# Layer 1's latent projections computed unfolded, layer 2's first split moved to VectorE, its stacks brought by SyncE, and the drain's value blocks in three pieces

## The chip, the core and the metric

One Trainium2 chip, one core of it. The metric is the device time of the whole program in microseconds; lower is better.

## The reference, cut to what matters

Sixteen sequences of 512 tokens of 128 features go through two layers. The change touches the mixture of experts in the first layer and the order of work in the second.

```python
xn = layernorm(x)                                # x: 16 x 512 x 128
x  = x + attn0(xn) + ffn0(xn)
# ffn0: lat = xn @ fc1.T                         # 128 -> 64
#       per token, for its 2 chosen experts e of 8, with weight s_e:
#         comb = sum_e s_e * relu2(lat @ w1[e].T) @ w2[e].T    # 64 -> 64 -> 64
#       routed = comb @ fc2.T                    # 64 -> 128
#       shared = relu2(xn @ up.T) @ down.T       # 128 -> 512 -> 128
# attn0: silu q, k, v; 0.5 * (1 + erf(q k / S + bias)), causal; times v
xn = layernorm(x)
x  = x + attn1(xn) + ffn1(xn)
# attn1: 16 heads of 8, rotary q and k, causal softmax, times v, times wo
# ffn1: 128 -> 512 with a low-rank part of the chosen one of 8 experts, relu, 512 -> 128
```

## The kernel before, in words

The code calls the layers `layer0` and `layer1`; here they keep these names. All 16 sequences pass through layer 0 first, then all through layer 1. Each engine has its own block, written out by hand, and runs a `turn` per sequence; semaphores join them. A turn of layer 0 does three stages at once: stage 0 normalises sequence s, stage 1 computes the projections of a = s - 1, stage 2 the output of b = s - 2.

**Layer 0 before.** `fc1` and `w1` are multiplied once at the start into `w1f` (128 x 512), `w2` and `fc2` into `w2f` (four blocks of 128 x 128): `folded` (L352) on TensorE, copied out by VectorE in `weights_made` (L610, L611). TensorE's `hidden` (L361) then computes eight blocks of 128 hidden units, each a 128x512 fp32 product into one of the two banks `G`: blocks 1 to 4 with `up`, 5 to 8 with `w1f`. ScalarE takes the relu of each (`relu`, L265) and squares the first four into `hs`. The gate weights are transposed (L423), copied, and spread over the rows (`spread`, L382) into the banks `BC`; VectorE multiplies them with the relu `rr` into `rw` (L561), GpSimd multiplies again with `rr` into `rh` (L218). `output` (L391) sums, for each of four tiles of 128 tokens, in the bank `Y`: 1 to 4 products of attention and `v` (L405), four of `hs` and `down` (L407), four of `rh` and `w2f` (L411). VectorE adds `Y` to the residual (L698), which is held in on-chip memory.

**Order of a turn of layer 0 on TensorE.** Transposes of the gate weights of b (L423), q/k (L431), h1, spread 0, values and gate (L443), h2, h3, spread 1, scores (L379) into `Z`, spread 2, scores, h4, spread 3, blocks 5 to 8 with a score between, output tile 0, transposes of xn of s (L488), output tiles 1 to 3.

**Layer 1 around the change.** q and k are projected (L1299, L1301), copied by ScalarE, stored with swapped pairs by SyncE (`swap_pairs`), rotated and split into three bf16 parts by GpSimd (`split`, L966 to L978). The parts of a side go to DRAM (`store_parts`, L859, which waits for the split) and come back as a stack of 48 rows with 12 loads (`load_stack`, L875, which waits for the store). SyncE issues all of these, except for the k side of the first sequence, which ScalarE issues in the next turn. TensorE then computes the scores twice: once for the row maxima (`maxima`, L1214, reduced by VectorE at L1462 to L1467) and once, transposed, for the exponentials (`scores`, L1261; ScalarE's `exponentials`, L1089). `values` multiplies `E` with `V`, four heads at a time on four column groups of the array, into `AVB` (L1278); ScalarE copies `AVB` out (`copy_values`) and stores it (`store_heads`).

**The drain.** After the last turn a hand-written loop of 47 steps does the rest: in each step a unit of maxima in two steps of three, a unit of scores, and in every fifth step a whole block of values (`all_values`). ScalarE's loop has one `exponentials` per step and copies and stores between.

Of the kernel before, what the change touches and what calls it, by code (L numbers as in the profile page):

```python
# [19 lines left out]
P = 128  # L20
# [9 lines left out]
LAT = 64  # L30
# [14 lines left out]
    ("fc1", D), ("w1", HID), ("w2", HID), ("fc2", D),  # L45
# [66 lines left out]
def layer0(nc, resid, x_d, prm0_d, cst0_d, cst, skew_d, for_layer1, lora_w):  # L112
    with ExitStack() as ctx:
# [9 lines left out]
        w1f, w2f = sb("w1f", [P, HID]), sb("w2f", [P, NC, D])  # L123
# [28 lines left out]
        first_in, fold_in, rest_in, hot_in, cst0_in, layer1_in = (sem("first_in"), sem("fold_in"), sem("rest_in"), sem("hot_in"),  # L152
# [3 lines left out]
        fold_ps, made = sem("fold_ps"), sem("made")  # L156
# [7 lines left out]
        gate_step, w3_ok = sem("gate_step"), sem("w3_ok")  # L164
        GATING = 14
# [7 lines left out]
        def value_gate(bank, tiles):  # L173
            return bank[:, 0:tiles * VG].rearrange("p (t c) -> p t c", c=VG)

# [88 lines left out]
        def _(act):  # L264
            def relu(a, g):  # L265

                act.wait_ge(hid_ps, 8 * a.i + g)
                src = G[(9 * a.par + g) % 2][:, :]
                if g <= NC:
# [4 lines left out]
                else:  # L274
# [3 lines left out]
                    nc.scalar.activation(rr[:, a.par, g - 5, :], src, ACT.Relu).then_inc(relu_ok, 1)  # L278

            def square(a, g):  # L280
                act.wait_ge(relu_ok, 8 * a.i + g)
# [10 lines left out]
            act.dma_start(prm_t[0:LAT, fold:rest], prm0_d[0:LAT, fold:rest]).then_inc(fold_in, 16)  # L292
# [5 lines left out]
            def turn(act, s, on):  # L298
# [8 lines left out]
                if on[1]:  # L307
                    act.wait_ge(qk_ps, a.i + 1)

                    if past(a.i):  # L310
                        act.wait_ge(uq_ok, a.i)
                    nc.scalar.activation(sigq[:, :], G[(9 * a.par) % 2][:, :], ACT.Sigmoid, bias=prm("bqk")
                                         ).then_inc(sigq_ok, 1)
                    relu(a, 1)
                if on[1]:
                    relu(a, 2)
# [8 lines left out]
                    nc.scalar.activation(sigv[:, :], vt[:, :], ACT.Sigmoid).then_inc(sigv_ok, 1)  # L325
                    square(a, 1)
                    square(a, 2)
                    relu(a, 3)
                    relu(a, 4)
                    square(a, 3)  # L330
                    square(a, 4)
                    for g in range(NC + 1, 2 * NC + 1):
                        relu(a, g)
# [4 lines left out]
                    nc.scalar.activation(att[:, a.par, :], wsc[:, :], ACT.Erf).then_inc(erf_ok, 1)  # L338
            over_sequences(act, turn, 2, 3)
# [3 lines left out]
        def _(pe):  # L343
# [8 lines left out]
            def folded(pe):  # L352

                pe.wait_ge(fold_in, 16)
# [1357 lines left out]
```

## Time and profile before

| | |
|---|---|
| three runs | 1208.16, 1202.41, 1195.63 us; median 1202.41 |
| profiled execution | 1206.9 us, its span 1205.1 us |
| TensorE busy | 1088.8 us (90%), mean granted clock 0.958 |
| VectorE, ScalarE, GpSimd busy | 777.4, 593.2, 504.1 us |

Layer 0 ends at about 387 us, and the first maxima of layer 1 start at 441 us. "Busy" adds up the instructions of an engine; a matmul's record holds also its way through the array, so several overlap. In the timeline, what stands in brackets is how long the engine was idle before the row, and what ended it. An fp32 product shows as two instructions.

### The profile page before, as it was taken

The numbers are of one execution on the slowest core, as the hardware profiler recorded it, in microseconds if no ns is written. First come the engines' busy times: TensorE is split into PE (matmuls) and PEld (weight loads), VectorE is DVE, ScalarE is ACT, GpSimd is POOL, SyncE is SP. The second block draws the span as 40 slices with busy tenths as digits, with TensorE's granted clock in tenths as the row PEclk, the third lists the DMA queues.
The fourth block names the chain that finished last, engine by engine and source line by source line (L and its number), as shares of the span: only waits on it lengthen the run. The fifth ranks groups of instructions, "written<-read, shape, count | busy, mean of one in ns | idle before, by whom it ended". The sixth has DMA issues, their size and how long they took to land.

```text
span 1205.1 us, 25277 instructions
## 1 busy us (share of the span) xinstructions
PE 1088.8 (90%) x10154; PEld 661.6 (55%) x10170; DVE 777.4 (65%) x1605; ACT 593.2 (49%) x821; POOL 504.1 (42%) x488
## 2 busy tenths in 40 slices
PE   7999999999996737899999999999999999999773
PEld 3667667667666414455455455555555555555341
DVE  4787787787773427676766676677676677666430
ACT  2453443443440201366656656655665665565572
POOL 2453453453442724633643643642652652651000
PEclk9999999999999758799999999999999999999897
DMA  5000000000000234225435434435435434534122
GB/s 187 18 10 10 19 10 10 18 10 10 1 2 3 65 51 85 67 73 116 111 95 125 114 96 119 116 91 121 119 93 114 120 94 112 123 97 98 57 67 72
DMA packets 83326, 87.89 MB, mean 73 GB/s; under 512 B 11545, under 2 KB 65834, under 8 KB 83082
## 3 DMA queue, kind: packets, MB, share of 16 engines
q1 hardware_dynamic: 62714, 55.38, 20.5%
q10 hardware_dynamic: 20496, 30.89, 8.2%
q8 instruction: 81, 1.33, 0.5%
q14 instruction: 35, 0.29, 0.1%
HBM read 42.66 MB, written 34.41 MB: 64 GB/s over the span
## 4 chain that ended last, share of the span: by engine, by line
PE 46%; DMA 8%; DVE 5%; POOL 3%; ACT 2%; issue 2%; ACTq 1%; SPq 0%; POOLq 0%
PE l_AVB L1278 11%; PE l_MB L1214 8%; PE l_TB L1261 4%; PE l_GB L1328 4%; PE l_X L1376 4%; DMA head_rows<-l_avs 4%; PE l_MB L1232 3%; PE l_TB L1232 3%; DVE l_negmax L1462 2%; DMA l_K<-qk_parts 1%; PE l_GB L1299 1%; PE l_GB L1301 1%; DMA qk_parts<-l_parts 1%; DVE l_negmax L1464 1%; PE l_X L1319 1%
## 5 line engine op out<-in xcount | busy, mean ns | idle before, releaser
L1089 ACT ACTIVATE l_E<-l_TB 128x1024 f32<-128x1024 f32 x297 | 304.3, 1024 | 239.6 <-PE l_TB L1232 239.6
L1462 DVE TENSOR_REDUCE l_negmax<-l_MB 128x2 f32<-128x1024 f32 x124 | 151.6, 1223 | 124.4 <-PE l_MB L1232 123.9
L1214 PE MATMUL l_MB<-l_K,l_Q 48*128 48x512 bf16 x992 | 124.0, 308 | 56.1 <-DMA l_K<-qk_parts 30.4
L1464 DVE TENSOR_REDUCE l_negmax<-l_MB 128x2 f32<-128x768 f32 x124 | 118.7, 957 | 83.7 <-PE l_MB L1232 83.7
L1278 PE MATMUL l_AVB<-l_E,l_V 128*16 128x512 f32 (+3 forms) x2048 | 153.4, 441 | 1.8 <-ACT l_E L1089 1.8
L1214 PEld LDWEIGHTS l_MB<-l_K,l_Q 48*128 48x128 bf16 x992 | 33.9, 94 | 182.4 <-issue 59.1
L990 POOL TENSOR_SCALAR l_mparts<-l_negmax 128x64 bf16<-128x64 f32 x15 | 5.8, 390 | 278.4 <-DVE l_negmax L1467 278.4
L1261 PE MATMUL l_TB<-l_Q,l_K 51*128 51x256 bf16 (+3 forms) x950 | 114.4, 297 | 2.8 <-ACT l_E L1089 2.8
L1467 DVE TENSOR_REDUCE l_negmax<-l_MB 128x4 f32<-128x1024 f32 x62 | 75.8, 1223 | 42.1 <-PE l_MB L1232 42.1
L1278 PEld LDWEIGHTS l_AVB<-l_E,l_V 128*16 128x16 f32 x2048 | 53.8, 97 | 88.4 <-issue 68.9
L1232 PE MATMUL l_MB<-l_mask_qk,l_identb 64*128 64x128 bf16 x620 | 94.7, 230 | 0.0
L218 POOL TENSOR_TENSOR l_rh<-l_rw,l_rr 128x512 f32<-128x512 f32 x64 | 81.0, 1277 | 32.4 <-DVE l_rw L561 32.4
L1232 PE MATMUL l_MB<-l_mask_qk_swap,l_ident_swap 64*128 64x128 bf16 x620 | 92.1, 231 | 0.0
L1376 PE MATMUL l_X<-params_sb,l_hid 128*128 128x128 f32 x512 | 84.4, 296 | 7.1 <-ACT l_hid L1186 5.5
L1232 PE MATMUL l_TB<-l_mask_kq,l_identb 64*128 64x64 bf16 (+1 forms) x594 | 88.8, 226 | 0.0
L1232 PE MATMUL l_TB<-l_mask_kq_swap,l_ident_swap 64*128 64x64 bf16 (+1 forms) x594 | 86.3, 226 | 0.0
L1376 PEld LDWEIGHTS l_X<-params_sb,l_hid 128*128 128x128 f32 x512 | 67.1, 195 | 20.0 <-ACT l_hid L1186 12.5
L966 POOL TENSOR_TENSOR l_rope<-l_rope,consts_sb 128x1024 f32<-128x1024 f32 x32 | 75.2, 2351 | 4.4 <-DMA l_rope<-l_rope 4.4
L1328 PE MATMUL l_GB<-l_xnT,params_sb 128*128 128x512 f32 x128 | 76.8, 686 | 0.0
L225 POOL TENSOR_SCALAR l_rstd<-l_mv 128x4 f32<-128x4 f32 x16 | 3.7, 230 | 167.3 <-DVE l_mv L626 167.3
L411 PE MATMUL Y<-l_w2f,l_rh 128*128 128x128 f32 x512 | 69.7, 280 | 4.3 <-POOL l_rh L218 3.3
L407 PE MATMUL Y<-l_params,l_hs 128*128 128x128 f32 x512 | 68.5, 277 | 0.0
(190 smaller groups left out, 2308.4 us busy)
## 6 DMA issues: line engine op xcount, KB each, us to landing
head_rows<-l_avs ACTq DMA_DIRECT2D x64, 256.0 KB, 2.7
l_Q<-qk_parts SPq DMA_DIRECT2D x192, 64.0 KB
qk_parts<-l_parts SPq DMA_DIRECT2D x31, 384.0 KB, 3.0
l_K<-qk_parts SPq DMA_DIRECT2D x180, 64.0 KB
l_rope<-l_rope SPq DMA_DIRECT2D x64, 128.0 KB, 2.1
resid<-x SPq DMA_DIRECT2D x16, 256.0 KB, 2.8
l_heads<-head_rows ACTq DMA_DIRECT2D x16, 256.0 KB, 4.1
l_normed<-recip_rows ACTq DMA_DIRECT2D x16, 256.0 KB, 3.3
```

Source lines behind the costliest of these rows:

```text
L218: nc.gpsimd.tensor_tensor(rh[:, c, :], rw[:, c % 2, :], rr[:, b.par, c, :], ALU.mult).then_inc(rh_ok, 1)
L966: tt(x, x, cst1.tile[:, 0:2 * S], ALU.mult).then_inc(rope_ok, 1)
L1089: nc.scalar.activation(E[:, buf, 1024 * n:1024 * n + 1024], banks[:, :, :].rearrange("p b c -> p (b c)"), ACT.Exp, scale=SCALE).then_inc(e ...
L1214: pe.matmul(banks[:, h % 2, lo:lo + w], Q[rows, m.par, g, qt * P:w], K[rows, m.par, g, 0:w], start=i < 2, stop=False, skip_group_check=True)
L1232: mm = pe.matmul(out, ident[lanes, :], rhs, start=False, stop=half == 1, skip_group_check=True)
L1261: pe.matmul(banks[:, h % 2, lo:lo + w], K[rows, t.par, g, kb * P:(kb + 1) * P], Q[rows, t.par, g, kb * P:S], start=i < 2, stop=False, skip ...
L1278: mm = pe.matmul(AVB[32 * h:32 * h + VW, kb * P:S], V[:, t.par, kb, 4 * q + h, :], E[:, buf, c:c + w], start=(kb == 0), stop=(kb == NT - 1))
L1328: pe.matmul(G[c % 2][:, :], prm("wi")[:, c * P:(c + 1) * P], xnT[:, :], start=True, stop=False)
L1376: mm = pe.matmul(X[:, i * P:(i + 1) * P], hid[:, c, i * P:(i + 1) * P], prm("wof")[:, c * D:(c + 1) * D], start=(c == 0), stop=(c == NC - 1))
L1462: last = red(negmax[:, m.par, 3, h:h + 2], banks[:, :, :], AX.X, ALU.max, negate=True)
L1464: red(negmax[:, m.par, 2, h:h + 2], banks[:, :, 0:384], AX.X, ALU.max, negate=True)
L1467: last = red(negmax[:, m.par, 1, 4 * j:4 * j + 4].rearrange("p (h b) -> p b h", b=2), banks[:, :, :].rearrange("p b (h n) -> p b h n", n=2 ...
```

## The change

- **Unfolded.** `w1f`, `w2f` and `folded` go. `fc1` is stored twice side by side, so that one product gives `lat` (64 rows, twice: rows 0 to 63 and 64 to 127) in a G bank; ScalarE copies it to `lat`. The hidden blocks r1 to r4 are products over 64 rows: r1 and r3 on the upper half of the array's rows, r2 and r4 on the lower, into the two G banks. At the end `w2` is applied to `rh` (four products with 64 output rows each, in alternation on the two halves of `BC[0]`); ScalarE copies the sum to `lat_out`; and four products with a doubled `fc2` finish `Y`.
- **Order.** h3 and h4 come before the second scores; of the shared products tiles 0 and 1 come before r3 (`output_opened`), tiles 2 and 3 stay in `output`; the latent sums come after tile 1, the products with `fc2` last. The parameters for it are loaded with all 128 rows, 512 KB instead of 320.
- **Layer 1.** For the first sequence VectorE runs the split, q's side at its step 4 and k's at step 7, all stages in a row. SyncE stores the k parts and loads their stack in its own turn. GpSimd's memsets of `V` and `low` wait for the first xn.
- **Drain.** Value block z is issued as kb 0, kb 1 and kb 2 with 3 in the steps 5z + 3, 5z + 4 and 5z + 5; copies, stores and loads move by one or two steps, `max_rows` comes one step earlier.

```diff
+            def latent(a):
+                act.wait_ge(hid_ps, NU * a.i + use("lat"))
+                nc.scalar.activation(lat[:, :], G[use("lat") % 2][:, :], ACT.Copy).then_inc(relu_ok, 1)
+            def latent_out(b):
+                act.wait_ge(lo_ps, b.i + 1)
+                if past(b.i):
+                    act.wait_ge(y_ps, b.i)
+                nc.scalar.activation(lat_out[:, :], BC[0][:, :], ACT.Copy).then_inc(lo_ok, 1)
...
+            def routed(a, g):
+                for i in range(2):
+                    n, c = use("r%d" % (g + i)), g + i - 1
+                    bank_free(a, n)
+                    if g == 1 and i == 0:
+                        pe.wait_ge(relu_ok, NU * a.i + use("lat"))
+                    lanes = slice(64 * i, 64 * i + 64)
+                    pe.matmul(G[n % 2][:, :], prm("w1")[lanes, c * P:(c + 1) * P], lat[lanes, :], start=True, stop=True
+                              ).then_inc(hid_ps, 1)
...
+            def latent_sums(b):
+                pe.wait_ge(rh_ok, NC * (b.i + 1))
+                pe.wait_ge(rw_ok, NC * (b.i + 1))
                 for c in range(NC):
+                    half = slice(64 * (c % 2), 64 * (c % 2) + 64)
+                    mm = pe.matmul(BC[0][half, :], prm("w2")[:, c * LAT:(c + 1) * LAT], rh[:, c, :],
+                                   start=c < 2, stop=c >= 2)
+                mm.then_inc(lo_ps, 1)
+            def routed_output(b):
+                pe.wait_ge(lo_ok, b.i + 1)
+                for t in range(NT):
+                    mm = pe.matmul(Y[:, t * P:(t + 1) * P], lat_out[:, t * P:(t + 1) * P], prm("fc2"),
+                                   start=False, stop=True, skip_group_check=True)
...
                 if on[1]:
-                    scores(a, 1, Z[1], 0)
-                    scores(a, 3, Z[1], 384)
+                    hidden(a, 3)
                     hidden(a, 4)
                 if on[2]:
                     spread(b, 3)
                 if on[1]:
-                    for g in range(NC + 1, 2 * NC + 1):
-                        hidden(a, g)
-                        if g == NC + 2:
-                            pe.wait_ge(z_ok, 3 * a.i + 1)
-                            scores(a, 2, Z[0], 0)
+                    scores(a, 1, Z[1], 0)
+                    scores(a, 3, Z[1], 384)
+                    routed(a, 1)
+                if on[2]:
+                    output_opened(b)
+                if on[1]:
+                    pe.wait_ge(z_ok, 3 * a.i + 1)
+                    scores(a, 2, Z[0], 0)
+                    routed(a, 3)
...
+                    if t == 1 and on[2]:
+                        latent_sums(b)
+                if on[2]:
+                    routed_output(b)
...
                     load_stack(sp, a, 0)
-                    if a.i:
-                        store_parts(sp, a, 1)
-                        load_stack(sp, a, 1)
+                    store_parts(sp, a, 1)
+                    load_stack(sp, a, 1)
...
             def constants_made(pool):
+                pool.wait_ge(xn_ok, 1)
...
-                    if k in SPLIT_AT and on[1]:
-                        split(a, *SPLIT_AT[k])
+                    if k in SPLIT_AT and on[1] and a.i:
+                        split(pool, nc.gpsimd, a, *SPLIT_AT[k])
...
+                    if k in (4, 7) and on[1] and a.i == 0:
+                        for stage in range(4):
+                            split(dve, nc.vector, a, (4, 7).index(k), stage)
...
-                    if i == 4:
+                    if i == 3:
                         max_rows(LAST.back(1))
...
                     if i % UN == 3:
-                        all_values(i // UN)
-                all_values(9)
+                        some_values(i // UN, (0,))
+                    if i % UN == 4:
+                        some_values(i // UN, (1,))
+                    if i % UN == 0 and i:
+                        some_values(i // UN - 1, (2, 3))
+                some_values(9, (0, 1, 2, 3))
```

## Rows read from the trace of the kernel before

**Rows 1.** The page: busy tenths and clock tenths in 40 slices of 30.1 us.
```profile
PE   7999999999996737899999999999999999999773
PEclk9999999999999758799999999999999999999897
```

**Rows 2.** Busy us in one stretch: PE, PEld, DVE, ACT, POOL, then clock, DMA share, GB/s.
```profile
180.00:240.00 60.00, 59.26 (x365) 44.39 (x367) 43.99 (x127) 23.97 (x45) 22.76 (x23) 1.00 0.05 14
```

**Rows 3.** Timeline of TensorE in layer 0: start, us, engine, line, operation, count.
```profile
32.31 0.40 PE L423 MATMUL BC<-l_identb,l_w 128*128 128x128 bf16 x4 [1.51 <-DVE l_w L553]
...
212.05 0.39 PE L423 MATMUL BC<-l_identb,l_w 128*128 128x128 bf16 x4
...
220.33 1.88 PE L375 MATMUL G<-l_xnT,l_w1f 128*128 128x512 f32 x4
222.04 0.59 PE L379 MATMUL Z<-l_qT,l_kT 128*128 128x256 f32 x2
...
225.97 1.16 PE L411 MATMUL Y<-l_w2f,l_rh 128*128 128x128 f32 x8 [0.39 <-POOL l_rh L218]
226.97 0.60 PE L488 MATMUL X<-consts_sb,l_xn 128*128 128x128 f32 x4
...
228.74 1.06 PE L411 MATMUL Y<-l_w2f,l_rh 128*128 128x128 f32 x8
229.64 0.83 PE L405 MATMUL Y<-l_v,l_att 128*128 128x128 f32 x6
...
368.66 0.39 PE L423 MATMUL BC<-l_identb,l_w 128*128 128x128 bf16 x4
```

**Rows 4.** Timeline: TensorE's first product of maxima.
```profile
441.13 0.61 PE L1214 MATMUL l_MB<-l_K,l_Q 48*128 48x512 bf16 x2 [23.14 <-DMA l_K<-qk_parts]
```

**Rows 5.** Chain of work in the drain: first and seventh value block.
```profile
1130.81 2.28 PE l_AVB L1278 x32
...
1177.71 2.28 PE l_AVB L1278 x32
```

**Rows 6.** Timeline of TensorE in layer 1: fp32 products on parts of the array.
```profile
606.04 2.35 PE L1278 MATMUL l_AVB<-l_E,l_V 128*16 128x512 f32 x32
...
677.12 1.02 PE L1333 MATMUL l_GB<-l_lowT,lora_w 64*128 64x512 f32 x4
678.28 0.39 PE L1214 MATMUL l_MB<-l_K,l_Q 48*128 48x384 bf16 x4
```

**Rows 7.** Timeline of the turn of rows 3: VectorE's last xn pair, ScalarE's erf.
```profile
225.89 0.59 DVE L584 TENSOR_SCALAR l_xn<-resid,l_mv,l_rstd 128x128 f32<-128x128 f32 x2
...
227.98 1.27 ACT L338 ACTIVATE l_att<-l_wsc 128x1280 f32<-128x1280 f32 x1 [2.88 <-DVE l_wsc L573]
```

**Rows 8.** Timeline of the first turn (VectorE) and the last (TensorE) of layer 0.
```profile
21.37 0.56 DVE L646 TENSOR_TENSOR l_vt<-X,l_params 128x384 f32<-128x384 f32 x1 [3.25 <-PE BC L443]
...
376.00 1.16 PE L411 MATMUL Y<-l_w2f,l_rh 128*128 128x128 f32 x8 [2.93 <-POOL l_rh L218]
...
377.59 1.92 PE L407 MATMUL Y<-l_params,l_hs 128*128 128x128 f32 x8
```

**Rows 9.** Timeline between the layers: xn on VectorE, the split of q on GpSimd.
```profile
390.72 3.65 DVE L1585 TENSOR_SCALAR l_xn<-resid,l_mv,l_rstd 128x128 f32<-128x128 f32 x4 [1.55 <-POOL l_rstd L1037]
...
401.73 2.35 POOL L966 TENSOR_TENSOR l_rope<-l_rope,consts_sb 128x1024 f32<-128x1024 f32 x1 [2.50 <-DMA l_rope<-l_rope]
...
409.07 1.18 POOL L978 TENSOR_TENSOR l_parts<-l_rest,l_parts 128x512 bf16<-128x512 f32 x1
```

**Rows 10.** Groups by line, 140 to 280 us: busy us and mean ns of one.
```profile
L561 DVE TENSOR_TENSOR l_rw<-l_rr,BC 128x512 f32<-128x512 f32 x24 | 16.4, 683 | 5.8 <-PE BC L388 5.3 <-issue 0.2
```

**Rows 11.** Chain of work between the layers: the store of k's parts.
```profile
418.82 9.48 DMA qk_parts<-l_parts
```

**Rows 12.** The columns of rows 2 while k's stack is loaded.
```profile
432.00:434.00 2.00, 0.00 (x0) 0.00 (x0) 0.00 (x0) 0.00 (x0) 0.00 (x0) 0.50 0.57 70
```

**Rows 13.** The page's groups: the exponentials.
```profile
L1089 ACT ACTIVATE l_E<-l_TB 128x1024 f32<-128x1024 f32 x297 | 304.3, 1024 | 239.6 <-PE l_TB L1232 239.6
```

More of the change, by code:

```diff
@@ new lines, in hidden, with latent @@
+            def hidden(a, g):
+                n = use("h%d" % g)
+                bank_free(a, n)
+                pe.matmul(G[n % 2][:, :], prm("up")[:, (g - 1) * P:g * P], xnT[:, a.par, :], start=True, stop=True
+                          ).then_inc(hid_ps, 1)
+            def latent(a):
+                n = use("lat")
+                bank_free(a, n)
+                if a.i == 0:
+                    pe.wait_ge(latent_in, 16)
+                pe.matmul(G[n % 2][:, :], prm("fc1"), xnT[:, a.par, :], start=True, stop=True).then_inc(hid_ps, 1)
@@ L408, in output @@
-                if t == 0:
-                    pe.wait_ge(rh_ok, NC * (b.i + 1))
-                for c in range(NC):
-                    mm = pe.matmul(out, rh[:, c, q], w2f[:, c, :], start=False, stop=(c == NC - 1))
-                if t == NT - 1:
-                    mm.then_inc(y_ps, 1)
+                    pe.matmul(Y[:, t * P:(t + 1) * P], att[:, b.par, lo:lo + P], v[:, b.par, kb, :], start=False, stop=False,
+                              skip_group_check=True)
+                if t >= 2:
+                    shared(b, t)
@@ L446, in turn @@
                     hidden(a, 2)
-                    hidden(a, 3)
+                    latent(a)
                 if on[2]:
@@ L875, in load_stack, with split @@
                     eng.dma_start(stack[lo:lo + DH, a.par, :, :], rows).then_inc(stack_in[side], 16)
+        def split(eng, ops, a, side, stage):
+            r0, r1, part = rope[:, side, 0, :], rope[:, side, 1, :], lambda k: parts[:, side, k, :]
+            ch, tt = part_chain, ops.tensor_tensor
+            if stage == 0:
+                if side == 0:
+                    ch.begin(eng, a)
+                eng.wait_ge(swap_in[side], 32 * (a.i + 1))
+                x = rope[:, side, :, :].rearrange("p c n -> p (c n)")
+                tt(x, x, cst1.tile[:, 0:2 * S], ALU.mult).then_inc(rope_ok, 1)
+            if stage == 1:
+                eng.wait_ge(rope_ok, 2 * a.i + side + 1)
+                if past(16 * a.i):
+                    eng.wait_ge(parts_out[side], 16 * a.i)
+                if a.i == 1 and side == 0:
+                    eng.wait_ge(part_chain.sem, part_chain.steps)
+                tt(part(0), r0, r1, ALU.add)
+                ch.step(tt(rest[:, 0, :], r0, r1, ALU.add))
+            if stage == 2:
+                tt(part(1), rest[:, 0, :], part(0), ALU.subtract)
+                ch.step(tt(rest[:, 1, :], rest[:, 0, :], part(0), ALU.subtract))
+            if stage == 3:
+                ch.last(tt(part(2), rest[:, 1, :], part(1), ALU.subtract))
+                if side == 1:
+                    ch.end()
         block = ctx.enter_context(nc.Block())
```

173 lines of the change are left out of this document (76 added, 97 removed).

## The prediction

> **What bounds the kernel now.** I read the page's slices first [rows 1]. The reader is to see three stretches. In the first 13 slices (layer 0 of the code, "layer 1" of the title) TensorE is at 9 tenths or more at full clock. In slices 14 to 17 it falls to 6, 7, 3 and 7 tenths, and its clock to 5 tenths. From slice 18 it is full again until the last three slices, where it thins out. Then I read the stretches: 59.26 of 60 us are TensorE's in mid layer 0, and VectorE has 43.99 [rows 2]. So layer 0 is paid for in matmul columns. Sixteen sequences pass through it, and the turn from one set of transposes to the next lasts (368.66 - 32.31) / 15 = 22.42 us [rows 3].
>
> Then the timeline of one turn. Two products of 128x512 in fp32 start at 220.33 and what follows starts at 222.04: 0.86 us for each, which I call a unit [rows 3]. Four products of 128x128 take 0.90 (228.74 to 229.64), the same price per column. Eight of the units per turn are the routed branch: four into the hidden banks (L375 with w1f), and 16 small products with w2f (L411). One stall of 0.39 us shows, before the first L411, for GpSimd [rows 3].
>
> Last the chain of work, for the two thin stretches. Between the layers it runs through GpSimd's split, a store, a load and 23.14 us of idle TensorE [rows 4]. At the end it alternates between value blocks, exponentials and maxima [rows 5].
>
> **Layer 0: the latent projections.** Removed per sequence: 8 units, four hidden ones at 1.71 a pair and about 0.1 lost between (3.5), four sets of L411 (3 x 0.90 + 1.00), and some 0.5 around the stall before the first of them: 7.7 us [rows 3]. Added: lat (one unit, 0.86); r1 to r4 as two pairs on 64 lanes; the four latent sums as two pairs on 64 output partitions; and fc2 as four small products (0.90). All hangs on whether the pairs overlap. The trace has both kinds in fp32. L1333 is two products of 64x512 on the two halves of the rows: all four instructions are over 1.02 us after the start, and the next work starts 1.16 after it, where two products in turn would need 1.72 [rows 6]. L1278 puts four heads on four column groups: a block has 4 x 1280 columns, 8.6 us at the unit's price if one followed another, and all 32 instructions are over 2.35 us after the start [rows 6]. I take overlap for both: each row pair 1.0, both column pairs together 1.9. Added: 0.86 + 2.0 + 1.9 + 0.9 = 5.7. By TensorE alone a turn would lose 2.0 us.
>
> The bound from both sides: with two separate products for each row pair the gain shrinks by 1.4, and for the column pairs by another 1.5. The Trainium skill (TensorEngine Tiling (Array Packing), Key Properties) speaks against such switches: a change of tiling mode drains the engine. By it every pair pays at its borders; the 1.16 against 0.86 of L1333 agrees, and my 1.0 and 1.9 hold no more than that.
>
> Now the order, since a shorter queue meets other engines. Counted from the turn's transposes (212.05), TensorE in the new order does qk, h1, values, h2, lat, scores, h3, h4, scores, r1/r2, two tiles of the shared products, a score, r3/r4 and one block: at the prices above it reaches the transposes of the next xn after 13.6 us. VectorE finishes that xn at 225.89 + 0.59 = 226.48, 14.4 after the start [rows 7], and nothing in its own chain is moved. So TensorE waits 0.8 us there; this is what is late next. From 14.5 on: transposes 0.43, one tile 0.45, latent sums 1.9, 7 blocks of 128 (1.56), 8 blocks (1.78), fc2 0.9: 21.5. So a turn falls from 22.42 to about 21.4 (in other turns VectorE is up to 0.3 earlier): 1.0 us. The two new ScalarE copies (0.6 each, as a 128x512 copy out of PSUM) are hidden. The one of lat_out comes after erf, which ends at 229.25, 17.2 after the start [rows 7], and fc2 wants it at 20.6. The one of lat is in front of squares and relus; r2 wants the relu of h4 at about 9.1 and gets it at 8.9. That cover is thin: without it up to 0.6 a turn, partly inside the 0.8. Fifteen turns x 1.0 = **15 us**, ends 3 (row pairs in turn, which uses up the 0.8) and 29 (VectorE not late).
>
> First turn: folded() goes, which is 3.7 us of TensorE at half clock. VectorE sat idle 3.25 before vt for the value product queued behind it [rows 8]. The new params piece is 512 KB instead of 320, which may hold up the second x a little. **3 us**, ends 0 and 4. Last turn: after GpSimd's last product (idle 2.93 before 376.00 [rows 8]) there were 37 blocks of 128, and there will be 19 and the latent sums: 37 x 0.223 - 19 x 0.223 - 1.9 = 2.1, and some of it at half clock: **2.5 us**, ends 0 and 4.
>
> **Between the layers.** Three parts lie on one chain. First, GpSimd's memsets wait for xn_ok. The four normalising instructions took 3.65 us beside the memset of V [rows 9]; in layer 0 a pair takes 0.59 [rows 7], so four take 1.2: -2.4. The Trainium skill (GPSIMD Engine Reference, Specifications) says that GpSimd's SBUF interfaces are shared with VectorE; this row agrees, though its instruction has one SBUF tensor. Second, the split. GpSimd has q's side from 401.73 to 409.07 + 1.18 = 410.25, 8.5 us [rows 9]. On VectorE a 128x512 tensor_tensor takes 0.683 [rows 10]; the 128x1024 one lies between that and twice that, 1.37, and I take 1.22, since a part of each instruction is fixed. One side is 1.22 + 5 x 0.68 + waits = 4.8: -3.7 more. Behind it on VectorE waits top1 (until 406 instead of 403.5), which the feed-forward of this sequence needs; TensorE is then idle for 23 us anyway, which hides 2.5. Third, k's side. Its parts are ready at about 411 instead of 418.8, and SyncE issues the store right after q's 12 loads. Before, it took 9.48 us to land [rows 11], beside the q loads and four swaps. A stack runs at about 70 GB/s [rows 12], so 768 KB take 11 us. q's parts are stored at 404.1 and about 3 us later the loads begin, to end at 418 or 419; the store on the same queue lands behind them, about 421 instead of 428.3. SyncE is blocked meanwhile, and the swaps of the second sequence queued behind it come behind k's loads too, at about 436. GpSimd does not miss them: in front of its split of them is an rstd that waits for VectorE, and VectorE for the first maxima. So the first maxima start at 441.13 - 7.3 [rows 4]: **7.3 us**, ends 2 (only xn's part) and 11 (the store overtakes the q loads).
>
> **The drain.** Value blocks started at 1130.81 and, as the seventh, at 1177.71: six intervals, 7.8 us each [rows 5]. Each holds five exponentials (1.024 [rows 13]) and a copy of 0.6, so ScalarE needs 5.7, about 6.3 with its hand-overs. It starves while a block of 2.28 us stands in TensorE's queue, and so does VectorE's chain of maxima. In pieces of 0.9, 0.7 and 0.7 a block fits in the waits for the row maxima. I take 6.8 an interval: 6 x 1.0 = **6 us**. The earlier max_rows may shorten the wait for the rows of LAST-1. Ends 0 and 11. The tail after the last block is as before.
>
> **Sum.** 15 + 3 + 2.5 + 7.3 + 6 = 33.8. The profiled execution took 1206.9 (span 1205.1), so 1173.1. The median of the three runs shown is 4.5 below it: 1168.6, say **1169**.
>
> **Rivals.** (a) TensorE stays the bound of the turn because VectorE's xn comes earlier with it, or clock and store come out well: 2.0 a turn is 15 us more, about 1155. For it: VectorE idles before it adds Y; against: its chain to xn starts with the turn. (b) One step fails alone: row pairs run in turn (12 us less, 1181), or the transition and drain give nothing (13 less, 1182). For it: r2 has a wait of its own between the two products, which L1333 has not. (c) Both kinds of pairs run in turn: a turn takes 22.4 - 7.7 + 0.86 + 3.44 + 3.44 + 0.9 = 23.3, +14 us in layer 0, against 18 gained elsewhere: about 1198, no change. Against: [rows 6]. (d) Slower: the new stall before xn's transposes drops the clock. After 2.93 us of idle before 376.00 a set of four blocks took 1.92 where it takes 1.06 [rows 3, 8], and the next likewise: 1.7 us. At such a stall each turn costs about 2.1 + 1.7 more than I have, so 1169 + 15 x 3.8 = 1226. It decides from a stall near 3 us; the present 0.4 to 0.8 leaves the slices at 9 [rows 1].
>
> **How the numbers follow.** Forecast 0.60, (a) 0.12, (b) 0.18, (c) 0.06, (d) 0.04. About 1% is what a measurement of this kernel can tell from no change: below 1190.4 counts as faster, above 1214.4 as slower. Forecast, (a) and (b) are faster: 0.90; (c) 0.06; (d) 0.04. The range takes in (a) and (b), from 1153 to 1190.
>
> **What would show it.** Layer 0: the interval between sets of wT transposes near 21.4, a wait of TensorE for xn at L488, r2 starting with r1 and not 0.86 later; wrong if the interval is 22 or more. Between the layers: xn in 1.2, VectorE's split in 4.8, TensorE idle some 16 us before the first l_MB product instead of 23.14. Drain: value pieces, intervals under 7, ScalarE's waits for TB and GB shorter. I would be wrong above all if pairs split by waits do not overlap.

## The result and the profile after

| | before | after |
|---|---|---|
| median | 1201.81 us (4 runs) | 1163.57 us (4 runs, 1155.0 to 1168.35) |
| ratio | | 0.968, 95% interval 0.9635 to 0.9724 |
| profiled execution, its span | 1206.9, 1205.1 us | 1168.35, 1166.5 us |
| TensorE busy, mean granted clock | 1088.8 us, 0.958 | 1071.1 us, 0.964 |

The predicted median was 1169, and 1173.1 for the profiled execution. The span fell by 38.6 us. The marks that cut it up are VectorE's first instruction of layer 1, the first `l_MB` product of the first and of the second sequence, the last `add_ffn`, and the last value block:

| stretch | before | after | gain |
|---|---|---|---|
| layer 0, to VectorE's first memset of layer 1 | 387.54 | 367.86 | 19.7 |
| from there to the first maxima | 53.59 | 45.88 | 7.7 |
| to the maxima of the second sequence | 41.81 | 38.07 | 3.7 |
| to the last `add_ffn` | 623.46 | 625.81 | -2.4 |
| to the last value block | 77.51 | 67.22 | 10.3 |
| the tail | 21.2 | 21.7 | -0.5 |

Three of the six are what the change was made of; the other three have to be told apart from noise first. The page, against [rows 1]:

```profile
PE   6999999999996676999999999999999999999883
PEclk9999999999998778999999999998999999999997
```

A slice is now 29.2 us. After the first slice TensorE still has 9 tenths through layer 0, the trough is slices 13 to 16 as 6, 6, 7, 6 with a clock no lower than 7 tenths in it, and the last slices are fuller than the 7, 7, 3 of before. (In [rows 1] too the 6, 7, 3 and 7 are slices 13 to 16; the prediction counted them as 14 to 17.)

**A turn of layer 0.** The timeline of TensorE, against [rows 3]:

```profile
181.79 0.39 PE L479 MATMUL BC<-l_identb,l_w 128*128 128x128 bf16 x4
...
190.06 1.03 PE L411 MATMUL Z<-l_qT,l_kT 128*128 128x384 f32 x4
191.02 1.13 PE L406 MATMUL G<-l_lat,l_params 64*128 64x512 f32 x4
192.08 2.05 PE L427 MATMUL Y<-l_params,l_hs 128*128 128x128 f32 x16
193.97 0.60 PE L411 MATMUL Z<-l_qT,l_kT 128*128 128x256 f32 x2
194.49 1.13 PE L406 MATMUL G<-l_lat,l_params 64*128 64x512 f32 x4
195.55 0.49 PE L447 MATMUL Y<-l_v,l_att 128*128 128x128 f32 x2
195.98 0.66 PE L545 MATMUL X<-consts_sb,l_xn 128*128 128x128 f32 x4
196.47 0.61 PE L447 MATMUL Y<-l_v,l_att 128*128 128x128 f32 x4
197.01 1.94 PE L458 MATMUL BC<-l_rh,l_params 128*64 128x512 f32 x8
198.88 0.94 PE L447 MATMUL Y<-l_v,l_att 128*128 128x128 f32 x6
199.65 1.06 PE L427 MATMUL Y<-l_params,l_hs 128*128 128x128 f32 x8
...
203.23 0.39 PE L479 MATMUL BC<-l_identb,l_w 128*128 128x128 bf16 x4
```

This turn is 203.23 - 181.79 = 21.44 us; over all fifteen the mean is 21.53, as the first takes 23.38. Read the starts, not the durations. A row pair (L406, r1 and r2) costs 192.08 - 191.02 = 1.06, where two units would be 1.72. Both column pairs (L458) cost 198.88 - 197.01 = 1.87, where four units would be 3.44. VectorE's and ScalarE's rows of the same turn:

```profile
195.33 0.59 DVE L645 TENSOR_SCALAR l_xn<-resid,l_mv,l_rstd 128x128 f32<-128x128 f32 x2
```
```profile
190.04 0.60 ACT L281 ACTIVATE l_hr<-G 128x512 f32<-128x512 f32 x1 [0.26 <-PE G L388]
...
199.00 0.60 ACT L297 ACTIVATE l_lat_out<-BC 128x512 f32<-128x512 f32 x1 [0.30 <-PE BC L458]
```

xn is ready at 195.92, 0.06 before TensorE's transposes of it start. The relu of h4 ends at 190.64 and r2's pair starts at 191.02; `lat_out` is ready at 199.60 and wanted at 202.3. So both new copies are hidden.

**Between the layers.** The chain of work, in order of time:

```profile
371.04 1.13 DVE l_xn L1653 x4
...
379.45 1.24 DVE l_rope L945
380.70 1.64 DVE l_parts L954
...
385.03 2.56 DMA qk_parts<-l_parts
...
391.75 8.26 DMA qk_parts<-l_parts
400.03 0.26 SPq L933
...
403.82 9.78 DMA l_K<-qk_parts
```

xn takes 1.13 where it took 3.65 [rows 9]. q's split runs from 379.45 to 385.01, 5.6 us instead of 8.5. k's parts are stored at 391.75 and SyncE starts their loads at 400.03; the data are there at 413.7. From the start of layer 1, k's store is issued 23.9 us later; before it was 418.82 - 387.54 = 31.3 [rows 11]. That is 7.4 us, nearly all of the 7.7. The issue of this store repeats well (31.2 in s5, which has the code of before here). What comes behind it does not: with one and the same code between the layers the first maxima come after 43.9 to 46.9 us in ten executions, and after 53.59 and 50.90 in the two with that of before. So the gain up to the maxima is known only to a few us.

**The drain.** The timeline of TensorE shows the pieces; the chain's last block is whole:

```profile
1097.69 1.05 PE L1338 MATMUL l_AVB<-l_E,l_V 128*16 128x512 f32 x8
1100.43 0.84 PE L1338 MATMUL l_AVB<-l_E,l_V 128*16 128x384 f32 x8
1102.08 0.84 PE L1338 MATMUL l_AVB<-l_E,l_V 128*16 128x256 f32 x16
```
```profile
1139.12 1.05 PE l_AVB L1338 x8
...
1144.84 2.38 PE l_AVB L1338 x32
```

Blocks three and nine of ten start at 1097.69 and 1139.12: six intervals of 6.9 us, where [rows 5] has 7.8. (The rows that [rows 5] and the prediction call the first and the seventh block are the third and the ninth of the drain.)

### The profile page after: what moved, and what is told of

It is laid out like the page before. It is cut to its first block, busy times and chain, and to the rows that moved or that the text cites. A ratio compares the mean times of both kernels' runs of the same rounds, so it can differ in the third digit from the quotient of the medians.

```text
span 1166.5 us, 24903 instructions
## 1 busy us (share of the span) xinstructions
PE 1071.1 (92%) x9936; PEld 614.8 (53%) x9936; DVE 781.5 (67%) x1615; ACT 612.7 (53%) x853; POOL 489.8 (42%) x476
## 3 DMA queue, kind: packets, MB, share of 16 engines
q1 hardware_dynamic: 63978, 56.56, 21.4%
## 4 chain that ended last, share of the span: by engine, by line
PE 47%; DMA 8%; DVE 6%; issue 2%; POOL 2%; ACT 2%; ACTq 1%; SPq 1%; POOLq 0%; DVEq 0%
PE l_AVB L1338 11%; PE l_MB L1274 8%; PE l_TB L1321 4%; PE l_X L1436 4%; PE l_GB L1388 4%; DMA head_rows<-l_avs 4%; PE l_MB L1292 3%; PE l_TB L1292 3%; DVE l_negmax L1527 2%; DVE l_negmax L1529 2%; DMA qk_parts<-l_parts 1%; PE l_GB L1359 1%; PE l_GB L1361 1%; PE l_X L1379 1%; DMA l_K<-qk_parts 1%
## 5 line engine op out<-in xcount | busy, mean ns | idle before, releaser
L1436 PEld LDWEIGHTS l_X<-params_sb,l_hid 128*128 128x128 f32 x512 | 66.9, 195 | 21.3 <-ACT l_hid L1246 13.8
L945 POOL TENSOR_TENSOR l_rope<-l_rope,consts_sb 128x1024 f32<-128x1024 f32 x30 | 70.5, 2351 | 3.1 <-DMA l_rope<-l_rope 3.1
L388 PE MATMUL G<-l_xnT,l_params 128*128 128x512 f32 x128 | 65.3, 613 | 2.0 <-DVE l_uq L694 2.0
L427 PEld LDWEIGHTS Y<-l_params,l_hs 128*128 128x128 f32 x512 | 61.0, 191 | 11.4 <-issue 10.6
```

The source lines that it names most:

```text
L945: tt(x, x, cst1.tile[:, 0:2 * S], ALU.mult).then_inc(rope_ok, 1)
L1436: mm = pe.matmul(X[:, i * P:(i + 1) * P], hid[:, c, i * P:(i + 1) * P], prm("wof")[:, c * D:(c + 1) * D], start=(c == 0), stop=(c == NC - 1))
```

## Experiments

Each is the changed kernel with one edit, unless it says otherwise. The table holds, for every profiled execution: the mean turn of layer 0, the end of layer 0, and then the stretches of the table above. The ratio is to the kernel before in the same set of runs.

| kernel | ratio (95%) | median | turn | layer 0 | to 1st maxima | to 2nd | to `add_ffn` | to last block |
|---|---|---|---|---|---|---|---|---|
| before | | 1201.81 | 22.42 | 387.54 | 53.59 | 41.81 | 623.5 | 77.5 |
| after | 0.968 (0.9635-0.9724) | 1163.57 | 21.53 | 367.86 | 45.88 | 38.07 | 625.8 | 67.2 |
| s1 after, again | 0.9713 (0.9664-0.9761) | 1167.27 | 21.56 | 366.67 | 46.91 | 41.21 | 622.0 | 65.9 |
| s2 row pairs in turn | 0.988 (0.9854-0.9906) | 1188.7 | 23.00 | 389.93 | 44.43 | 41.74 | 626.5 | 65.9 |
| s3 column pairs in turn | 0.9935 (0.9903-0.9967) | 1198.26 | 23.41 | 396.35 | 43.94 | 40.66 | 627.1 | 67.3 |
| s4 xn early | 0.9675 (0.964-0.9709) | 1163.47 | 21.29 | 362.56 | 46.32 | 40.11 | 622.0 | 65.8 |
| s5 before + layer 0's part | 0.9805 (0.9748-0.9862) | 1180.53 | 21.43 | 364.70 | 50.90 | 41.02 | 617.7 | 77.0 |
| s6 drain of before | 0.9756 (0.9706-0.9805) | 1175.88 | 21.55 | 367.0 | 46.19 | 38.86 | 628.5 | 77.0 |
| s7 whole blocks | 0.9777 (0.973-0.9823) | 1177.78 | 21.43 | 364.86 | 44.76 | 39.36 | 631.0 | 74.0 |
| s8 `max_rows` late | 0.9718 (0.967-0.9766) | 1170.39 | 21.53 | 367.62 | 46.64 | 39.53 | 622.9 | 67.9 |
| s9 split on GpSimd | 0.9675 (0.9624-0.9725) | 1164.55 | 21.56 | 366.81 | 48.87 | 38.43 | 621.2 | 65.9 |
| s10 memsets early | 0.974 (0.9686-0.9793) | 1172.89 | 21.43 | 366.16 | 46.30 | 40.11 | 628.6 | 67.3 |
| s11 after, five rounds | 0.9671 (0.9621-0.9721) | 1162.73 | 21.43 | 364.70 | 44.98 | 36.98 | 624.2 | 67.4 |
| s12 xn early, five rounds | 0.9651 (0.961-0.9692) | 1161.4 | 21.29 | 364.60 | 46.71 | 39.99 | 621.6 | 65.9 |

### s1: the changed kernel once more

> The changed kernel once more, beside the three that follow. Every theory: ratio to the kernel before 0.968, turn of layer 0 (from one set of transposes of the gate weights to the next) 21.5 us, first maxima of layer 1 45.9 us after VectorE's first instruction of it. What it tells apart is the 3.7 us that the second sequence's k stack gained in the first profile: if they are the change's, its loads again land about 5.4 us after the last of them is issued; if they are the state of the transfers in one execution, about 9 us is as likely.

It gives the noise of each stretch. The way to the second sequence's maxima is 41.21 us here, 38.07 in the first profile and 36.98 in a third (s11), in one and the same kernel. The last of the loads of its k stack landed 5.37 us after its issue in the first profile and 6.56 here, between the two values that were expected. So the 3.7 us of the first table are not shown to be the change's. The stretch to the last `add_ffn` goes from 617.7 to 631.0 over the executions: 625.8 to 631.0 in the four whose clock line has a single 8 between slices 18 and 36 (slice 28 in the first profile), 617.7 to 627.1 in the ten without. What repeats is the turn and the drain. In the nine profiles whose layer 0 is that of the change the mean turn is 21.43 to 21.56, and that spread is the first turn alone: it takes 21.9 us where the granted clock is 1.00 from 28 to 60 us, and 23.4 to 23.9 where it is 0.95. The thirteen behind it take 21.37 to 21.45 in all nine.

### s2 and s3: do the halves of the array really work at once?

```diff
-                    lanes = slice(64 * i, 64 * i + 64)
+                    lanes = slice(0, 64)
```

> Both products of a routed pair work on rows 0 to 63, so they can't overlap. Theory (they overlap in the changed kernel and TensorE bounds the turn): each pair costs 0.8 us more, a turn 1.6 less what the wait for xn gives back (0.1 to 0.2): 22.9 to 23.1 instead of 21.5, 22 us in all, ratio about 0.986. Rival (VectorE's xn bounds the middle of the turn): the first 0.8 disappear and the turn is 22.3, about 12 us in all, ratio 0.978. Rival (the pairs never overlapped): no difference.

```diff
-                    half = slice(64 * (c % 2), 64 * (c % 2) + 64)
+                    half = slice(0, 64)
...
-                                   start=c < 2, stop=c >= 2)
+                                   start=c == 0, stop=c == NC - 1)
...
-                    mm = pe.matmul(Y[:, t * P:(t + 1) * P], lat_out[:, t * P:(t + 1) * P], prm("fc2"),
+                    mm = pe.matmul(Y[:, t * P:(t + 1) * P], lat_out[0:LAT, t * P:(t + 1) * P], prm("fc2")[0:LAT],
```

> All four latent sums go to partitions 0 to 63 and so follow one another; the copy of the sum and the products with fc2 use 64 rows. Theory (column pairs overlap): 4 x 0.86 = 3.4 us in the place of 1.87, +1.6 a turn, less 0.1 to 0.3 for borders that go or come with fc2 on 64 rows: turn 22.9 to 23.1, 22 us in all, ratio 0.986. Rival (they never overlapped): no difference.

The row pair of s2 and the column sums of s3, each with the row that follows:

```profile
200.58 1.98 PE L406 MATMUL G<-l_lat,l_params 64*128 64x512 f32 x4
202.49 2.05 PE L427 MATMUL Y<-l_params,l_hs 128*128 128x128 f32 x16
```
```profile
207.69 3.65 PE L458 MATMUL BC<-l_rh,l_params 128*64 128x512 f32 x8
211.26 0.94 PE L447 MATMUL Y<-l_v,l_att 128*128 128x128 f32 x6
...
213.82 1.06 PE L427 MATMUL Y<-l_params,l_hs 128*128 128x128 f32 x8
214.81 1.16 PE L465 MATMUL Y<-l_params,l_lat_out 64*128 64x128 f32 x8
215.90 0.40 PE L479 MATMUL BC<-l_identb,l_w 128*128 128x128 bf16 x4
```

On one half of the rows the pair takes 1.91 instead of 1.06, on one half of the columns the four take 3.57 instead of 1.87: 0.85 and 1.70 more, each a unit of 0.86 per product that no longer shares its time. The mean turn grew by 1.47 and by 1.9, the steady one from 21.43 to 22.97 and 23.41. In s2 that is 1.54 and not 1.70, as the wait for xn (0.16, see s4) goes with it. In s3 it is more than the 22.9 to 23.1 expected, and the total 31 us instead of 22. The last rows of s3 show where 0.3 of that comes from: its `fc2` products run on 64 rows, and they take 1.09 (215.90 - 214.81) and the eight before them 0.99 (214.81 - 213.82), where each set takes 0.89 on 128 rows. So both overlaps are shown, in fp32, and also where the second product has a wait of its own in front that is already satisfied. Either one lost costs about what layer 0 brought, or more: s3 ends within 1% of the kernel before.

### s4 and s12: was VectorE's xn late?

```diff
-                    normalise(s, x, (0, 1))
+                    normalise(s, x, (0, 1, 2, 3))
```

The later call for tiles 2 and 3 is dropped, so all four are normalised early. s12 is the same kernel in five rounds, beside s11, the changed kernel in five.

> VectorE normalises all four tiles of xn before the last spread product and the second scores, so xn is ready about 2 us earlier in the turn, and the last product with the gate weights 0.6 later. Theory (TensorE bounds the turn, the wait for xn is 0.2 us or less): turn 21.3 to 21.5, 0 to 3 us in all, ratio 0.965 to 0.969. Rival (VectorE bounds it, as the prediction had it): 0.8 a turn, 20.7, 12 us in all, ratio 0.958.

> The changed kernel once more, in five rounds, as the measure for the next one: 0.966 to 0.972; turn of layer 0 21.5 us.

> The changed kernel with all four tiles of xn normalised first, in five rounds. Theory (TensorE waited about 0.2 us a turn for xn): turn 21.3 us and 3 to 4 us less in all, ratio 0.003 under that of the changed kernel in the same call. Rival (what the first look showed was the state of one execution): the same ratio and the same turn.

```profile
212.65 0.49 PE L447 MATMUL Y<-l_v,l_att 128*128 128x128 f32 x2
212.97 0.60 PE L545 MATMUL X<-consts_sb,l_xn 128*128 128x128 f32 x4
```

The two products before the transposes take 0.32 instead of 0.43. The mean turn is 21.29 in both profiles; the steady ones take 21.27 or 21.28, against 21.43 in the nine others: 0.16 each. So the wait was there and was no more than 0.1 to 0.2, not 0.8; without it a turn is 21.3, not 20.4. In the whole time that is about 2.4 us by the turns. The medians of s11 and s12 are 1.3 apart and their intervals overlap, so a gain of s12 over the change is not resolved.

### s5: layer 0's part alone, on the kernel before

The edit is the diff's part in layer 0, put into the kernel before: `lat`, `lat_out`, the new order and the larger load; layer 1 and the drain are those of before.

> Only the first layer's part of the change on the kernel before; layer 1 and the drain as before. Theory (the parts add up): layer 0 ends 19 to 20 us earlier, the first maxima follow 53.6 us after VectorE's first instruction of layer 1 as before, the drain is as long as before: ratio about 0.983 to 0.985. Rival (part of what layer 0 gives is lost again in the transition, because the chain there waits for transfers that don't come earlier): under 15 us, ratio above 0.988.

Median 1180.53 against 1206.71 of the kernel before beside it. Layer 0 ends at 364.70, 22.8 earlier in these two executions, more than the 19 to 20 expected; in the first profile of the changed kernel the granted clock is 0.94 up to 28 us and 0.95 from there to 60, here and in the kernel before it is 1.00. The ratio, 0.9805, is lower than the 0.983 to 0.985 expected too; the profiled execution also gains 5.8 us in the stretch to the last `add_ffn`, whose instructions are those of before. Two more things are worth seeing. Its drain, which is that of before, takes 77.0, as before. And its way to the first maxima, whose instructions are those of before, takes 50.90 instead of 53.59:

```profile
395.92 8.30 DMA qk_parts<-l_parts
...
408.32 7.15 DMA l_K<-qk_parts
```

Up to the store of k it is 31.2 us in both (395.92 - 364.70, and 31.3 before); the store took 8.30 instead of 9.48 [rows 11], and the stack 7.15 where the kernel before needed 8.59. So the transfers alone vary by 2.6 us, and the split is better judged by the instructions up to the store.

### s6, s7 and s8: what in the drain paid

s6 puts back the whole drain of before, ScalarE's copies and stores too:

```diff
-                    if i > 6 and (i - 7) % UN == 0:
-                        store_heads(*quad_left((i - 7) // UN))
+                    if i > 5 and (i - 6) % UN == 0:
+                        store_heads(*quad_left((i - 6) // UN))
...
-                    if i > 5 and (i - 6) % UN == 0:
-                        copy_values(*quad_left((i - 6) // UN))
+                    if i >= 5 and i % UN == 0:
+                        copy_values(*quad_left(i // UN - 1))
...
+                        all_values(i // UN)
+                all_values(9)
```

s7 keeps the new drain, with whole blocks:

```diff
-                        some_values(i // UN, (0,))
-                    if i % UN == 4:
-                        some_values(i // UN, (1,))
-                    if i % UN == 0 and i:
-                        some_values(i // UN - 1, (2, 3))
+                        some_values(i // UN, (0, 1, 2, 3))
```

s8 only moves `max_rows` and its copy back by a step:

```diff
-                    if i == 4:
+                    if i == 5:
...
-                    if i == 3:
+                    if i == 4:
```

> The changed kernel with the whole drain of the kernel before (whole value blocks, max_rows in step 4, copies, stores and loads in their old steps). Theory: the drain is worth about 10 us, which is the difference of the two profiles between the last feed-forward sum and the last value block (77.5 against 67.2): 1174 us, ratio 0.977. Rival (the prediction's size, 6 us, and the rest came by chance): 1170, ratio 0.973.

> The changed kernel, but each value block is issued whole in step 5z + 3 as before; copies and stores keep the new, later steps, max_rows the new, earlier one. Theory (a whole block of 2.3 us starves ScalarE and the chain of maxima): as slow as the old drain or slower, +8 to +11 us, about 1173. Rival (the gain is from max_rows one step earlier): within 3 us of the changed kernel.

> The changed kernel with max_rows of LAST-1 again in step 4 and its copy in step 5, pieces kept. Theory (the pieces make the gain): 0 to 2 us slower, the wait for the rows 2 to 4 us as before. Rival (max_rows makes it): 4 us or more slower.

From the last `add_ffn` to the last block: 77.0, 74.0, 67.9, against 65.9 to 67.4 in the changed kernel. So the pieces are worth some 7 us of the 10 (s7 was expected 8 to 11 slower) and the early `max_rows` 0 to 2. Who stopped waiting is seen in the groups by line, ScalarE, over the whole drain: first s6 (1080 to 1157 us), then s7 (1080 to 1154), then the changed kernel (1077 to 1145):

```profile
L1152 ACT ACTIVATE l_E<-l_TB 128x1024 f32<-128x1024 f32 x24 | 24.6, 1024 | 10.5 <-PE l_TB L1291 10.5
L1152 ACT ACTIVATE l_E<-l_GB 128x1024 f32<-128x1024 f32 x23 | 23.6, 1025 | 16.4 <-PE l_GB L1291 16.4
```
```profile
L1152 ACT ACTIVATE l_E<-l_TB 128x1024 f32<-128x1024 f32 x24 | 24.6, 1023 | 11.1 <-PE l_TB L1292 11.1
L1152 ACT ACTIVATE l_E<-l_GB 128x1024 f32<-128x1024 f32 x23 | 23.6, 1025 | 12.6 <-PE l_GB L1292 12.3 <-issue 0.3
```
```profile
L1152 ACT ACTIVATE l_E<-l_TB 128x1024 f32<-128x1024 f32 x24 | 24.6, 1024 | 7.4 <-PE l_TB L1292 7.3
L1152 ACT ACTIVATE l_E<-l_GB 128x1024 f32<-128x1024 f32 x23 | 23.5, 1023 | 8.7 <-PE l_GB L1292 8.7
```

The same 47 exponentials; before them ScalarE was idle 26.9 us in s6, 23.7 in s7 and 16.1 in the changed kernel. The 7.6 us between the last two are the pieces. The granted clock over these stretches is 0.97 in both, so they are queueing.

The 3 us between s6 and s7 are less clear. They hold the later copies, stores and loads, the early `max_rows` and one output product two steps later, all at once; and the clock is 0.93 in s6 against 0.97 in s7, which by an estimate (77 x 0.07 less 74 x 0.03) can be worth up to 3.2 us. Which of these brings them is not shown. Each of the three kernels has one profile here, and the totals don't resolve it either: their intervals overlap, and s7's median is 1.9 us above that of s6.

### s9 and s10: the parts between the layers

s9 gives the split of the first sequence back to GpSimd; SyncE still brings both stacks, and the memsets still wait for xn. s10 lets the memsets of `V` and `low` run early again.

```diff
-                    if k in SPLIT_AT and on[1] and a.i:
+                    if k in SPLIT_AT and on[1]:
```
```diff
-                pool.wait_ge(xn_ok, 1)
```

> The changed kernel with the first sequence's split back on GpSimd in its eight steps; SyncE still brings both stacks and the memsets still wait for xn. Theory (the split is 3.7 us of the q side's chain and 7 us of the k side's): the q parts are ready 3.6 us later, the k parts 7 us later, and since k's store then lies behind the end of the q loads and not within them, the first maxima come 3.5 to 5 us later than in the changed kernel (50 after VectorE's first instruction instead of 46 to 47); ratio about 0.974. Rival (the loads set it, the split is hidden): under 1.5 us later.

> The changed kernel, but GpSimd's memsets of V and low don't wait for the first xn. Theory (they hold up VectorE's normalising): the four instructions take 3.65 us again and not 1.1, everything up to the first maxima is 2.4 us later; ratio 0.971. Rival (the casts of VectorE, which the memsets now hold up, cost as much on the changed kernel): within 1 us.

SyncE's queue in s9:

```profile
387.15 0.39 SPq L917 DMA_DIRECT2D qk_parts<-l_parts  x1
390.06 4.10 SPq L933 DMA_DIRECT2D l_Q<-qk_parts  x12
395.61 0.38 SPq L917 DMA_DIRECT2D qk_parts<-l_parts  x1
402.19 4.10 SPq L933 DMA_DIRECT2D l_K<-qk_parts  x12
```

q's parts are stored 20.3 us after the start of layer 1 (17.2 in the changed kernel), k's 28.8 after it (23.9). The first maxima start after 48.87, against 45.88, 46.91 and 44.98 in three executions of the changed kernel (43.9 to 46.9 in all ten with its code there): the split's move is worth 2 to 4 us (expected 3.5 to 5), less than the 4.9 by which k's store was late. In the total it does not show: 1164.55 against 1162.73 for the changed kernel beside it (s11), with intervals that overlap. The reason is in the queue: here the store took 6.6 us to land, in the changed kernel 8.3. In every kernel with SyncE's queue the loads of k start 12.1 to 13.8 us after the first load of q. By that time q's twelve loads are over; a k store that is ready earlier lands behind them all the same.

In s10 the overlap of GpSimd's memset and VectorE's xn comes back, and another goes away:

```profile
369.34 3.65 DVE L1652 TENSOR_SCALAR l_xn<-resid,l_mv,l_rstd 128x128 f32<-128x128 f32 x4 [1.55 <-POOL l_rstd L1099]
...
381.54 0.69 DVE L954 TENSOR_TENSOR l_parts<-l_rope 128x512 bf16<-128x512 f32 x1
```

xn is 3.65 again, 2.5 longer, but the first instruction of the split is 0.69 and not 1.64. q's parts are stored 18.8 us after the start, 1.6 later than in the changed kernel, and the first maxima start after 46.30, inside the spread of the changed kernel. So the wait on the memset buys 1.6 us at the q store and less than the spread at the maxima. The total is another matter: the median is 1172.89, and that of the changed kernel beside it (s11) 1162.73, with intervals of the ratio that just overlap. Of the 10.2 us between their profiled executions 4.4 lie in the stretch to the last `add_ffn` and 3.1 in that to the second sequence's maxima, where the same code varies as much (s1), 1.3 are between the layers and 1.5 in layer 0. So these 10 us are not shown to be the memsets', and not shown to be chance.

## Why the prediction came out as it did

**What bounds the kernel, and the forecast.** TensorE's columns in layer 0, the chain in the trough, the queue in the drain: all three readings held. 1169 was predicted and 1163.57 measured, in the range of 1153 to 1190. In the profiled execution the difference is 1173.1 - 1168.35 = 4.8, and goes by stretch as 4.3 for the drain, 3.7 for the second sequence's stack (noise, by s1) and 0.4 between the layers, less 0.8 in layer 0, 2.4 in the stretch to the last `add_ffn` and 0.5 in the tail. Several terms missed, in both directions.

**Layer 0, the turn: the result held, two steps behind it did not.** Predicted 21.4, measured 21.44 in the steady turn. The overlap, on which the step hung, is as taken (1.06 for 1.0, 1.87 for 1.9). But "by TensorE alone a turn would lose 2.0", to 20.4, is wrong: s4 has no wait for xn and its turn is 21.29. The 0.9 in between is, but for 0.1 in the pairs, in two places.

- Removed were 7.5 and not 7.7 us: the turn of [rows 3] that was read has a stall of 0.39 for GpSimd and lasts 22.72, longer than the mean of 22.42, so the stall was counted against a mean that holds less of it.
- The missing term: the products beside a change of the array's shape take longer. In the turn shown above the scores in front of r1 take 0.96 (191.02 - 190.06) where the same ones took 0.87 in the trace of before, the sixteen shared products behind the pair 1.89 where two times 0.89 is 1.79, the scores before r3 0.52 for 0.45, the two products behind r4 0.32 for 0.22 (s4, without the wait), and around the latent sums 0.54 for 0.45 and 0.77 for 0.67. Six borders, about 0.55 us a turn, 8 us in all. That a border costs what stands ahead of it is shown by s3, where `fc2` went to 64 rows: the eight unchanged products ahead take 0.10 more. The transposes behind it take 0.23 where they took 0.22, and the 64-row products themselves 0.20 more. So what makes the 0.1 behind the pairs is not shown; the weight loads, shown at the end, are a candidate.

The Trainium skill (TensorEngine Tiling (Array Packing), Key Properties) says that changing the tiling mode drains the engine. The trace agrees, with about 0.1 at each side of a pair, and the pair at 1.06 instead of 0.86. The prediction weighed that rule inside the pair and left it out at the neighbours.

The other step, "TensorE waits 0.8 us" for xn, is off the opposite way: TensorE comes 0.5 later (14.1 after the turn's start instead of 13.6), VectorE 0.3 earlier, and what is left is 0.1 to 0.2. The two misses cancel. Rival (a), 2.0 a turn and 1155, rested on the first of them: s4 takes the wait away and finds 0.16 of its 1.0.

**First and last turn.** 3 and 2.5 us were predicted. The first set of transposes came at 29.80 instead of 32.31, 2.5 us, of which 0.8 was there when TensorE reached its first transposes of xn (at 9.00 and not 9.83), ahead of anything the change touches on it (8.8 to 9.3 in all the other executions but one, 10.94 in s2). With the clock at 1.00 up to there the first set comes at 28.1 to 28.6, 3.7 to 4.2 us earlier, more than the 3 of the sum. The last turn went from 17.5 to 13.8, 3.8 us; the term was too small, for GpSimd's product is waited for 1.65 us and no longer 2.93, and the products behind it are no longer at half clock. The timeline of TensorE:

```profile
360.09 1.94 PE L458 MATMUL BC<-l_rh,l_params 128*64 128x512 f32 x8 [1.65 <-POOL l_rh L226]
...
362.73 1.06 PE L427 MATMUL Y<-l_params,l_hs 128*128 128x128 f32 x8
```

The same eight products took 1.92 in [rows 8]. Layer 0 as a whole: 20.5 predicted, 19.7 measured in the two profiles: 2.5 at the start, 13.4 for the fifteen turns (22.42 - 21.53 is 0.89, not the steady 1.0, as the first turn is 23.38 and not 22.70; the clock from 30 to 60 us is 0.94 and was 1.00), 3.8 at the end. So the 20.5 against 19.7 is in part luck: where the clock is 1.00 all through this stretch layer 0 ends at 364.70 to 364.86 (s5, s7, s11), 22.7 to 22.8 earlier than in the one profile of before. What the sum had too small is then the first turn by about 1 and the last by 1.3.

**Between the layers.** 7.3 predicted, 7.7 measured, 7.4 of it up to k's store. That the rest is only 0.3 is partly chance, as the transfers vary by more. By its steps: xn at 1.13 was as said (1.2). The split was to take 4.8 and takes 5.6; 0.95 of that is one instruction beside GpSimd's residual add, which the prediction did not look for:

```profile
379.69 2.10 POOL L1109 TENSOR_TENSOR resid<-resid,params_sb 128x512 f32<-128x512 f32 x1
```

The k store landing behind the q loads was right in kind: 8.26 us, against 2.56 for the same store into an empty queue. K's loads then took 9.78 to land where 8.59 stood before. TensorE's idle time before the first maxima, forecast as 16, is 11.09: the feed-forward of the first sequence now starts later (top1 behind the split) and fills more of it; in s9, where top1 comes early again, the idle time is 22.55. The cover of 2.5 us held. s9 shows that of the sum the split itself is 2 to 4.

**The drain.** 6 predicted, 10.3 measured. The mechanism was right, ScalarE starved behind a whole block (s6, s7). The size was not, and this is the term of the sum that was mis-sized most: an interval was taken as 1.0 shorter and counted six times. From the third block to the ninth it was 0.9 shorter, 5.5 us in six. But the drain has ten blocks. The two intervals before those fell from 10.8 us each (1109.21, 1119.86, 1130.81 in the chain of before) to 8.2 (1081.38, 1088.93, 1097.69), 5.3 us more, and they were left out of the sum. There the clock has a part: it is 0.86 over the first 25 us of the drain before (and in s5 and s6), 0.92 or 1.00 over the first 21 in the ten profiles with the pieces. One block of before took 4.40 us where the others take 2.28, at a granted clock of 0.50 (1.2 GHz):

```profile
1119.86 4.40 PE l_AVB L1278 x32
```

By an estimate (25 x 0.14 less 21 x 0.08) that can be up to 1.8 of the 5.3 us; whether the longer waits brought the clock down is not shown. "The earlier max_rows may shorten the wait" was a hedge; s8 gives it 0 to 2.

**Rivals.** (b) a step that brings nothing: none was found. (c) both kinds of pairs in turn was priced too low: it says a turn of 23.3 and 1198, but s2 adds 1.47 and s3 1.9 to 21.5, which makes 24.9 (0.3 of it s3's `fc2` on 64 rows) and, at 1167.3 for the changed kernel beside them, some 1213 to 1217, an estimate, as no run has both. It would have been slower than before, and not the same; the 12 us in (b) for the row pairs alone are 21 in s2, for the 0.8 that were to be used up first were not there. (d) a stall that drops the clock: layer 0 from 180 to 240 us has 59.92 us of TensorE at 1.00:

```profile
180.00:240.00 60.00, 59.92 (x322) 37.50 (x322) 48.18 (x130) 30.93 (x58) 28.63 (x27) 1.00 0.05 14
```

## What to carry to other kernels

When two independent half-array products can sit next to each other in the queue, they run for little more than the price of one (1.06 us where one takes 0.86), also with a satisfied wait between them; put them together and in as few places as possible, since the work beside each change of shape took 0.1 us longer as well. A long block in the queue of the engine that others wait for is worth cutting into pieces that fit its waits: that gave 7 us here without saving a column. And test a term by taking it away, even when the total is right: here two errors of nearly a microsecond a turn hid each other.

## What the runs showed of the hardware

- A store of 384 KB lands 2.56 us after its issue with an empty queue, and 6.6 to 9.7 us after it behind twelve loads of the same queue (6.6 in s9, 8.26 in the changed kernel, 9.7 in s1). The same stack load varies by 1.4 us between executions with the same instructions (8.59 and 7.15).
- GpSimd slows VectorE with a plain memset: four normalising instructions take 3.65 instead of 1.13 us; with the memset moved behind them it is the next instructions that pay, one cast of 128x64 at 2.77 where it took 0.18 before:

```profile
372.20 2.77 DVE L1507 CAST l_ident_swap<-consts_sb 128x64 bf16<-128x64 f32 x1
```

  GpSimd is slowed too: its residual add is 2.10 beside VectorE's split and 1.27 without (s10). The Trainium skill (GPSIMD Engine Reference, Specifications) names the cases of this contention: VectorE instructions in a 2-port performance mode or with two SBUF inputs. The casts have one SBUF input; whether they run in such a mode no row tells.
- After a pair on 64 rows the next weights are not loaded ahead: TensorE's weight loads of L427 begin at 192.08, with their first products, after 0.76 us of idle time:

```profile
192.08 1.86 PEld L427 LDWEIGHTS Y<-l_params,l_hs 128*128 128x128 f32 x16 [0.76 <-issue]
```

  Between products on all 128 rows they run ahead: those of L465 begin at 202.22, their products at 202.33.
